# A decoder's fourth layer: head halves exchanged by copies, rotation on DVE over 1024 columns, values evicted by ACT

**Trace summary.** How to read it: one execution, slowest core, us unless ns; L and a number is a source line. 1 busy time by engine, 2 the same in 40 slices (tenths; PEclk the granted TensorE clock), 3 DMA queues, 4 the chain that set the end, 5 groups by cost and what they waited for, 6 DMA issues and landing times.

```text
span 1543.2 us, 26878 instructions
## 1 busy us (share of the span) xinstructions
PE 1083.2 (70%) x10287; PEld 881.9 (57%) x10287; DVE 934.5 (61%) x2494; ACT 525.2 (34%) x1131; POOL 437.5 (28%) x575
## 2 busy tenths in 40 slices
PE   4635733894878949568476388499899898897661
PEld 2624512863568636568364387477677676685451
DVE  6595777576755766412587211287797796886611
ACT  1543623471634717122221055213315126024020
POOL 2021012051412514110524600286151340431214
PEclk7566565996879969679676599799999999898576
DMA  9000100000000000066100378300000000002053
GB/s 295 35 15 1 23 12 8 2 16 0 1 1 12 19 1 2 18 239 211 41 8 16 107 235 275 104 21 23 8 2 8 1 2 8 1 18 93 14 147 85
DMA packets 66286, 82.21 MB, mean 53 GB/s; under 512 B 17704, under 2 KB 53232, under 8 KB 65904
## 3 DMA queue, kind: packets, MB, share of 16 engines
q1 hardware_dynamic: 62064, 72.09, 15.0%
q0 software_dynamic: 4096, 8.40, 1.8%
HBM read 65.13 MB, written 15.34 MB: 52 GB/s over the span
## 4 chain that ended last, share of the span: by engine, by line
PE 49%; DVE 27%; ACT 7%; DMA 6%; POOL 6%; issue 5%; SPq 1%; DVEq 0%; POOLq 0%; ACTq 0%
PE psum L559 40%; PE psum L563 9%; DMA region_a<-e_dram 4%; DVE stats L1499 2%; DVE region_b L2109 1%; POOL sorted_dram L2500 1%; DVE soft L1887 1%; DVE mx L1890 1%; DVE region_b L1499 1%; ACT L1164 1%; POOL sorted_dram L2558 1%; POOL region_a L2562 1%; DVE mv L1503 1%; ACT mT L1174 1%; ACT region_b L1174 1%
## 5 line engine op out<-in xcount | busy, mean ns | idle before, releaser
L559 PE MATMUL psum<-xnT,wd 128*128 128x256 f32 x568 | 150.1, 418 | 6.0 <-DVE soft L1887 4.5
L2387 POOL TENSOR_TENSOR veps<-mv,eps 128x2 f32<-128x2 f32 (+1 forms) x60 | 12.5, 208 | 417.5 <-DVE mv L1503 417.3
L559 PEld LDWEIGHTS psum<-xnT,wd 128*128 128x128 f32 x568 | 114.2, 209 | 27.5 <-DVE soft L1887 8.1
L1164 ACT ACTIVATE soft<-soft 128x512 f32<-128x512 f32 (+1 forms) x110 | 67.0, 616 | 168.0 <-POOL soft L2435 146.2
L563 PE MATMUL psum<-consts,xn 128*128 128x128 f32 x88 | 25.8, 403 | 134.9 <-DVE xn L1509 134.4
L2435 POOL TENSOR_TENSOR soft<-soft,mx 128x512 f32<-128x512 f32 x64 | 66.7, 1042 | 147.3 <-DVE mx L1890 147.3
L559 PE MATMUL psum<-region_b,region_a 128*128 128x128 f32 (+1 forms) x696 | 94.7, 293 | 18.6 <-DMA region_a<-e_dram 17.1
L2477 POOL TENSOR_TENSOR region_b<-t_a,t_b 128x256 f32<-128x256 f32 x128 | 92.2, 727 | 40.0 <-DVE t_b L2098 33.9
L1168 ACT ACTIVATE probsT<-psum 128x512 f32<-128x512 f32 (+1 forms) x134 | 71.0, 557 | 87.8 <-PE psum L563 87.3
L559 PEld LDWEIGHTS psum<-region_b,region_a 128*128 128x128 f32 (+1 forms) x696 | 85.7, 204 | 26.3 <-DMA region_a<-e_dram 22.4
L563 PEld LDWEIGHTS psum<-consts,xn 128*128 128x128 f32 x88 | 14.9, 170 | 145.4 <-issue 135.8
(11 more groups left out here) (442 smaller groups left out, 2761.5 us busy)
## 6 DMA issues: line engine op xcount, KB each, us to landing
region_a<-e_dram SPq DMA_DIRECT2D x39, 514.0 KB, 4.6
region_a<-e_dram SPq DMA_DIRECT2D x19, 768.0 KB, 5.4
wd<-wd_dram SPq DMA_DIRECT2D x1, 4454.0 KB, 24.2
region_b<-e_dram SPq DMA_DIRECT2D x1, 4096.0 KB, 13.5
y_sorted_dram<-region_b SPq DMA_DIRECT2D x58, 64.0 KB, 4.3
region_b<-sorted_dram SPq DMA_DIRECT2D x13, 256.0 KB, 3.3
sorted_dram<-hpad SPq DMA_DIRECT2D x1, 3072.0 KB, 13.2
region_c<-sorted_dram SPq DMA_DIRECT2D x12, 256.0 KB, 3.6
```

Of the source, the lines that this page charges most:

```text
L559: return nc.tensor.matmul(o, l, r, start=start, stop=stop)
L1164: own.did(nc.scalar.activation(o, i, f, **k), sig_)
```

**Old kernel.**

| what | value |
|---|---|
| median of 3 runs (range) | 1546.01 us (1544.04 to 1550.96) |
| the profiled execution's own time / its span | 1544.99 us / 1543.2 us |
| mean granted TensorE clock of the span | 0.799 |
| the fourth layer's attention stretch | 995 to 1380 us of the span |
| busy in it: PE, DVE, POOL, ACT | 340.33, 314.47, 160.60, 107.59 us of 385 |
| granted clock and DMA share in it | 0.94, 0.03 |

**Computes.**

```python
def _rope(x, sin, cos):
    d = x.shape[-1] // 2
    x_hi, x_lo = (x[..., :d], x[..., d:])
    y_lo = x_lo * cos + x_hi * sin
    y_hi = x_hi * cos - x_lo * sin
    return jnp.concatenate([y_lo, y_hi], axis=-1)
...
proj = x @ W_in.T + b_in          # 128 -> 3 * 1024
...
q = _rope(q, sin, cos)
k = _rope(k, sin, cos)
```

**Patch.** Queries and keys are projected once. ACT evicts them with their bias to the tile that scores are made from. The sync engine then copies that tile to a second one with the head halves exchanged, four copies of 32 partitions (128 KB each) per stream, head half and q or k. DVE multiplies the copy by sine and the original by cosine, each over 1024 columns, and adds them in place. ACT evicts the values without bias; the value bias goes through the output projection once, between the experts of the second layer and the third layer, into the output bias. POOL has no part in the rotation any more. The two swapped weight tables are no longer loaded.

```diff
 # PE, heads8
-                    for k, names in enumerate((("w3q", "w3qs"), ("w3k", "w3ks"))):
-                        for c in range(4):
-                            for i in range(2):
-                                o = P * (4 * hh + c)
-                                full(D_, g, (t, "p", k, c, i), C[names[i]][:, o:o + P], W.xnT, "dve")
-                        yield
+                    def project(k, name):
+                        for i in range(2):
+                            b = D_.claim(pe, g, (t, "p", k, i), "act")
+                            for c in range(2):
+                                o = P * (4 * hh + 2 * i + c)
+                                ins = mm(b[:, N2 * c:N2 * c + N2], C[name][:, o:o + P], W.xnT)
+                            D_.fill(g, (t, "p", k, i), ins)
+
+                    project(0, "w3q")
+                    yield
+                    project(1, "w3k")
+                    yield
                     for i in range(T2):
-                        b = D_.claim(pe, g, (t, "v", i), "dve")
+                        b = D_.claim(pe, g, (t, "v", i), "act")
...
-                    pe.wait_ge(QK.sem, QK.at(g, 8 * hh + 7))
+                    pe.wait_ge(QK.sem, QK.at(g, 2 * hh + 1))
...
 # PE, between experts("m1") and four_streams(program_d2)
+            b = D_.claim(pe, 0, "value_bias", "dve")
+            pe.wait_ge(sig("value_bias_wide", 1).sem, 1)
+            for c in range(8):
+                ins = mm(b[:, 0:P], wide_bias[:, P * c:P * c + P], C["w3o"][:, P * c:P * c + P], c == 0, c == 7)
+            D_.fill(0, "value_bias", ins)
...
 # ACT, heads8
-                    yield
-                    yield
+                    def project(k, name):
+                        if hh:
+                            D_.take(act, g, (("l3a", s, 0), "s", 1))
+                        for i in range(2):
+                            b = D_.take(act, g, (t, "p", k, i))
+                            for c in range(2):
+                                ins = nc.scalar.activation(W.qk3[:, k, 2 * i + c, :], b[:, N2 * c:N2 * c + N2], ACT.Identity,
+                                                           bias=C[name][:, 4 * hh + 2 * i + c:4 * hh + 2 * i + c + 1])
...
+                    project(0, "b3q")
+                    yield
+                    project(1, "b3k")
+                    yield
...
+                    for i in range(T2):
+                        b = D_.take(act, g, (t, "v", i))
+                        for e in range(2):
+                            r = slice(64 * e, 64 * e + 64)
+                            ins = nc.scalar.activation(W.vbd3[r, 2 * i:2 * i + 2, :, e, :],
+                                                       b[r, :].rearrange("p (s q d) -> p s q d", s=2, q=4), ACT.Identity)
...
 # DVE, heads8
-                    for k, names in enumerate((("b3q", "b3qs"), ("b3k", "b3ks"))):
-                        for c in range(4):
...
-                            for i, (buf, table) in enumerate(((W.t_a, "sinF" if k else "sinFq"), (W.t_b, "cosF" if k else "cosFq"))):
-                                b = D_.take(dve, g, (t, "p", k, c, i))
-                                D_.done(own, g, (t, "p", k, c, i), V.scalar_tensor_tensor(
-                                    heads(buf[:, n % 3, :], B2), heads(b[:, 0:N2], B2), C[names[i]][:, 4 * hh + c:4 * hh + c + 1],
-                                    bc(C[table].unsqueeze(1), [P, B2, SEQ]), ALU.add, ALU.mult))
-                        yield
...
-                    for i in range(T2):
-                        b = D_.take(dve, g, (t, "v", i))
-                        for e in range(2):
...
-                            ins = V.tensor_tensor(W.vbd3[r, 2 * i:2 * i + 2, :, e, :],
...
+                    yield
+                    yield
+                    for k, tables in enumerate((("sinFq", "cosFq"), ("sinF", "cosF"))):
+                        wait_load(dve, ("turned", s, k), 2 * g + hh, 4)
+                        for name, part in zip(tables, (W.turned[k], W.qk3[:, k, :, :])):
+                            view = part.rearrange("p c (q t) -> p c q t", q=B2)
+                            own.did(V.tensor_tensor(view, view, bc(C[name].unsqueeze(1).unsqueeze(1), [P, 4, B2, SEQ]), ALU.mult))
+                        own.sync()
+                        own.did(V.tensor_tensor(W.qk3[:, k, :, :], W.qk3[:, k, :, :], W.turned[k], ALU.add), QK)
                     yield
...
 # POOL, heads8
-                            own.did(G.tensor_tensor(W.qk3[:, k, c, :], W.t_a[:, n % 3, :], W.t_b[:, n % 3, :], ALU.add),
-                                    stage("d3", "ready", s))
...
 # SP
+            def turn_halves(g, hh, s):
+                W, t = HALF[s], ("l3a", s, hh)
+                for k in range(2):
+                    if hh:
+                        QK = stage("d3", "ready", s)
+                        sp.wait_ge(QK.sem, QK.at(g, k))
+                    for i in range(2):
+                        D_.wait_read(sp, g, (t, "p", k, i))
+                    for r in range(0, P, 32):
+                        dma(W.turned[k][r:r + 32, :, :], W.qk3[r ^ 32:(r ^ 32) + 32, k, :, :], ("turned", s, k), 4)
+
+            for g in range(GROUPS):
+                for hh in range(2):
+                    for s in range(HALVES):
+                        turn_halves(g, hh, s)
...
```

More of the change, by code:

```diff
@@ L83 @@
            "d2": {"xn": 6, "var": 3, "rstd": 3, "max": 0, "shift": 1, "exp": 1, "rowgroup": 0, "ready": 1},
-           "d3": {"xn": 4, "var": 2, "rstd": 2, "max": 4, "shift": 4, "exp": 8, "rowgroup": 3, "ready": 16}}
+           "d3": {"xn": 4, "var": 2, "rstd": 2, "max": 4, "shift": 4, "exp": 8, "rowgroup": 3, "ready": 4}}
 LAG = 0
@@ L320, in build @@
         wdn_nat = region_c[:, 1024:1376]
-        t_a = sb("t_a", [P, 3, TOK])
-        t_b = sb("t_b", [P, 3, TOK])
+        t_ab = sb("t_ab", [P, 6, TOK])
+        t_a, t_b = t_ab[:, 0:3, :], t_ab[:, 3:6, :]
+        halves_turned = sb("halves_turned", [P, HALVES, 4, N2])
         soft = sb("soft", [P, 4, TOK])
@@ L384, in build @@
         oraw = region_c[:, 2048:2048 + TPG * 132].rearrange("p (j h d) -> p j h d", j=TPG, h=4)
+        wide_bias = t_b[:, 0:2, :].rearrange("p a t -> p (a t)")
         psum = ctx.enter_context(nc.psum_tensor("psum", [P, BANKS, 512], F32))
@@ L456, in half @@
             W.o_tm = tiles(t_a[:, 2, N])
+            W.turned = [halves_turned[:, i, :, :], t_ab[:, 0:4, N]]
             W.acts, W.o3, W.oT3, W.qk3, W.vbd3 = acts[:, :, :, N], o3[:, T, :], oT3[:, :, N], qk3[:, :, :, N], vbd3[:, B]
@@ L1385, in heads8 @@
                     t = ("l3a", s, hh)
+                    def project(k, name):
[6 more added lines that the diff above has]
+                                                           bias=C[name][:, 4 * hh + 2 * i + c:4 * hh + 2 * i + c + 1])
+                                if c == 0:
+                                    own.did(ins)
+                            D_.done(own, g, (t, "p", k, i), ins)
+                    project(0, "b3q")
                     yield
+                    project(1, "b3k")
                     yield
+                    if hh == 0 and g == 0:
+                        act.wait_ge(sig("d_vbd3_zero", 1).sem, 1)
+                    if hh:
+                        D_.take(act, g, (("l3a", s, 0), "o", T2 - 1))
+                    for i in range(T2):
[4 more added lines that the diff above has]
+                                                       b[r, :].rearrange("p (s q d) -> p s q d", s=2, q=4), ACT.Identity)
+                            if e == 0:
+                                own.did(ins)
+                        D_.done(own, g, (t, "v", i), ins)
                     yield
@@ L2090, in heads8 @@
                     t = ("l3a", s, hh)
-                    for k, names in enumerate((("b3q", "b3qs"), ("b3k", "b3ks"))):
-                        for c in range(4):
-                            n = 8 * hh + 4 * k + c
-                            if n >= 3:
-                                dve.wait_ge(QK.sem, QK.at(g, n - 3))
-                            for i, (buf, table) in enumerate(((W.t_a, "sinF" if k else "sinFq"), (W.t_b, "cosF" if k else "cosFq"))):
-                                b = D_.take(dve, g, (t, "p", k, c, i))
-                                D_.done(own, g, (t, "p", k, c, i), V.scalar_tensor_tensor(
-                                    heads(buf[:, n % 3, :], B2), heads(b[:, 0:N2], B2), C[names[i]][:, 4 * hh + c:4 * hh + c + 1],
-                                    bc(C[table].unsqueeze(1), [P, B2, SEQ]), ALU.add, ALU.mult))
-                        yield
@@ L2102, in heads8 @@
-                    if hh == 0 and g == 0:
-                        dve.wait_ge(sig("d_vbd3_zero", 1).sem, 1)
-                    for i in range(T2):
-                        b = D_.take(dve, g, (t, "v", i))
-                        for e in range(2):
-                            r = slice(64 * e, 64 * e + 64)
```

(27 more changed lines are left out.)

**Effect.** The kernel now needs 1.1% more time.

The changed kernel took 1559.55 us (median of 20 runs, range 1548.40 to 1569.49), the kernel before 1544.58 us (median of 20, range 1533.30 to 1553.58): a ratio of 1.0106 with a 95% interval of 1.0086 to 1.0127, slower by 1%. The profiled execution of the changed kernel took 1563.3 us with a span of 1561.5 us, a little above its median.

What follows compares the result with a forecast made beforehand. PE and DVE, handing over to each other, were taken to bound the stretch. Of 66 us of PE saved, about 1 us per group, 4 in all, reaches the end, less any clock loss: 1546 us, range 1522 to 1572.

Steps and rivals of the forecast that it cites:

- PE's halved projections: Fourth layer's self-attention, four groups: half of 132.2 us of projection records goes, about 66 us of PE, little reaching the end.
- The rotation: On DVE, 24 operations over 1024 columns per group at 1.2 us each: 29 us per group, 14.6 per head half.
- The first chain: First projection to first masked score: 23.7 us before, 21.5 to 22 predicted, a gain of 1 to 2 us.
- The first projection and its eviction: Start of the first chain: 2.1 us for eight projection records, then 0.9 us of eviction.
- from the first copy's issue to the first rotation: Copy term of the first chain: about 3.6 us, four quarters in parallel perhaps sooner.
- The second chain: First masked score to second head half's first score: 31.6 us before, 31 predicted, no gain.
- The head outputs: In the second chain: done at about 16.4 us, since ACT evicts projections ahead of the probabilities; 14.6 of rotation follows.
- The tail of a group: End of each group, after the second chain: may give 0.8 us.
- If the granted clock falls after PE's waits: PE waits some 5 to 9 us for each rotation; a lower clock afterwards gives back 1 to 2 us per group.
- The strongest way to the other side: Copies land early enough and chains close up as DVE's busy time did: 7 us per group, 28 in all, 1518 us.

**Why the prediction was wrong.**

The main cause of the measured 15 us: work that went back and forth chunk by chunk became a relay of project, evict, copy, rotate and score, and DVE, which had less to do, stood idle for two waits of that relay. The first is for the copies, ahead of the first head half's rotation. The second is for the first half's head outputs (the products of probabilities and values), since DVE's fixed order put the second half's whole rotation behind them.

The second wait made the loss against the kernel before. In the first group it took 5.19, 2.26 and 0.18 us, 7.6 together, and then came a block of rotation of 14.1 us for which PE waited in turn. The second stretch of a group, from the first masked score of the first head half to that of the second, took 33.4 us on average over the four groups, against 30.1 in the kernel before: 13.1 us in all. With the query rotation alone moved ahead of the head outputs, the second stretch fell back to 30.1 us, and the kernel from 1559.55 to 1550.48 us.

The first wait took what the first stretch, from the start of a group to its first masked score, could have gained. In a kernel that leaves the exchange out, and so does not compute the layer, the first stretch fell by 4.8 us a group and the kernel to 1542.84 us. With both waits taken away, again without the exchange, the kernel took 1518.96 us, 1.6% below the kernel before.

The prediction said 1546 us, no clear change, within 1522 to 1572. Point by point:

- *PE's halved projections save about 66 us that hardly reach the end.* The reading was right, the size was not. The projection rows of the stage went from 132.2 to 81.3 us busy, 50.9 less, since the mean record rose from 408 to 467 ns; and the time of a group rose. What was saved on PE turned into waiting for DVE and, after the waits, into work at half rate.
- *The rotation takes 14.6 to 15 us per head half for both streams.* Right: 14.5 us in the first half (1017.54 to 1032.01), 14.1 in the second. One operation over 1024 columns took 1.22 us, where 1.2 was estimated.
- *The first chain, from the first projection to the first masked score, takes 21.5 to 22 us and gains 1 to 2.* Its terms add up to 21.2 to 21.6, and it took 24.5 us in the first group (before: 23.7) and 23.4 in the second (before: 22.6). Two terms were too small. The first projection and its eviction took 4.6 us to the first copy (1007.51 to 1012.07) and not 3.0: the granted clock was 0.50 from 1007.51 to 1011.20, where the prediction took the average of 64 records of which most ran faster. And from the first copy's issue to the first rotation it took 5.5 us in the first group and 4.3 in the second, not 3.6: the four quarters go out 0.63 to 0.68 us apart on average, so the last starts about 2 us after the first, and landed 3.2 to 3.4 us later in the first group and 2.3 in the second. The rule on overlap in the Trainium skill, in the page "DMA: Bandwidth & Descriptors", section "Rules for kernel authors", is to issue a transfer early and wait on it late. The trace agrees: ahead of the first head half DVE had no other work and stood idle for 9.92 us until the first copies had landed; in the second half the first copies were issued at 1040.83, DVE came to them at 1051.24 and waited for none.
- *The second chain, from there to the second head half's first masked score, stays as it was, 31 against 31.6 us.* This is the step that failed, at both ends. The head outputs were put at 16.4 us after the first masked score, with ACT as the reason; they were done at 19.3 us (1032.01 to 1051.3), and PE worked without a gap from its scores to the last of them. After its wait for the rotation PE did the scores in 3.32 us, where equal records took 1.91 at the faster rate, and the next projections in 3.78 and not 1.89. Behind that came the 14.1 us of rotation, 33.4 us in all. The kernel before, in turn, needed 31.6 us in the first group only, and 29.6 in the other three. In the first one DVE waited 1.91 us for a POOL sum that stood behind gathers:

```profile
1033.88 0.95 POOL L2515 DMA_INDIRECT region_a<-y_sorted_dram,mlw  x1 [0.30 <-issue]
1035.61 0.48 DVE L2098 SCALAR_TENSOR_TENSOR t_a<-psum,vecs,consts 128x256 f32<-128x256 f32 x1 [1.91 <-POOL region_b L2477]
```

- *The tail of a group gives 0.8 us.* From the second half's first masked score to the next group's start, 0.2 us a group came back.
- *If the granted clock falls after PE's waits, 1 to 2 us per group are lost.* The mechanism was right: the clock of the second stretch fell from 1.00 to 0.82 in the second group, between the levels of 2.4 and 1.2 GHz. With extra products on PE in front of the first half's scores, the second stretches fell by 5.4 us over four groups, 1.4 a group; but in the one group that kept the faster rate through scores and projection the second stretch fell by 3.0 us. The page "TensorE: Matmul & The Clock Gate" of the Trainium skill, section "Part 1: The HAM clock gate", says that PE runs at 1.2 GHz after idling and at 2.4 GHz when busy. The trace agrees: eight equal records took 3.78 us at a granted clock of 0.50, just after a wait, and 1.89 us at 1.00.
- *The strongest way to the other side: chains that close up as DVE's busy time did, 7 us per group, 1518 us.* The measured kernel did not go that way. The run with both waits taken away took 1518.96 us, but that it meets the figure is luck: it makes no copies, and the 7 us do not follow from the prediction's rows, by which DVE's busy time falls by 12.8 us per group (41.8 of evictions against 29 of rotation). In the two stretches of the second group it fell by 9.4.

The values' part of the change was not wrong: with ACT evicting the values and all else as before, the kernel took 1537.54 us, against 1544.27 before. It gained 2.2 us a group in the first stretch and nothing in the second, since PE and DVE were both near the limit there (27.73 and 28.77 us busy of 29.58): of what DVE was spared, 6.04 us became waiting for PE.

With the earlier query rotation the kernel still took 1550.48 us, 5.9 above the kernel before. The copies left in it are more than that: without them it took 1518.96 us.

**What to carry to other kernels.**

Less busy time on both of the engines that hand over to each other does not shorten a stage if the work that is left comes in larger blocks: count, for each block, which engine waits while it runs and what stands in order ahead of it. When a copy is put between two engines, give the engine that waits other work to do, by moving its instructions in its own order; here a shift of one rotation by one step, with no work taken away, was worth 9 us. And take the length of a stretch from several groups, not from the first.

**What the runs showed of the hardware that had not been expected.**

- Four copies of 128 KB from the sync engine were issued 0.63 to 0.68 us apart on average (2.52 to 2.70 us for four). Each landed 2.3 us after its issue, and 3.2 to 3.4 us in the first group's query copies, beside POOL's gathers. Where eight followed each other, in the kernel with the earlier query rotation, they held the queue for 5.17 us, longer than one copy took to land.
- Half the projection work did not make PE less busy in the second stretch: 29.61 us in the second group against 27.73 us in the kernel before, at a clock of 0.82 and not 1.00. Of the 29.61 us, 3.32 are scores that the kernel before does ahead of this stretch.
- The two waits hid each other. With the wait for head outputs taken away by the earlier query rotation the kernel gained 9.1 us, with the copies taken away 16.7, 25.8 in sum; with both taken away it gained 40.6 us. Where the query rotation alone came earlier, DVE waited 4.36 us for a copy instead.
